# A transformer block in fp32: weighted sums in alternating output rows, and a new order of the pieces on every engine

### What is the reference?

```python
xl = _ln(transpose(x), norm1_w, norm1_b)          # over the 192 channels
xl = roll(xl, (-3, -3)); xw = windows of 49 tokens
q, k, v = split(xw @ qkv_w.T + qkv_b)
attn = softmax(q @ k.T * dh ** -0.5)              # per window and head
out = attn @ v                                    # the weighted sums
out = out @ proj_w.T + proj_b
xl = _ln(roll(out back, (3, 3)), norm2_w, norm2_b)
h = gelu(xl @ fc1_w.T + fc1_b, approximate=False) # 192 -> 768
h = h @ fc2_w.T + fc2_b                           # 768 -> 192
return transpose(h) + shortcut
```

### What was edited?

The weighted sums of one pair of windows are six matmuls with 64 output rows. Before, window by window, they wrote lower, upper, lower rows (heads 0-1, 2-3, 4-5). Now the four of heads 0 to 3 come first and then the two of heads 4-5, of which the second window's goes to the upper rows of its bank, so that lower and upper rows alternate throughout. The rest of the output thus lies in both halves of the bank, and ScalarE and VectorE take it out in two halves each (`o_rest`). The pieces of all engines stand in a new order with new lags (five instead of four at most), `BANK_USES` follows, and ScalarE's list has all Exp pieces together and all Gelu pieces together. Cut from the diff here: the new lists of VectorE and GpSimd, in which the same pieces stand in another order, GpSimd's `residual` with a lag of 5.

```diff
@@ -57,15 +57,15 @@
 
 
 
-BANK_USES = [("qkv", 4, 2, 1), ("fc1", 5, 0, 4), ("qkv", 3, 1, 1), ("pt", 1, 6, 2), ("x2", 0, 3, 3),
-             ("vt", 0, 7, 1), ("x2", 1, 2, 3), ("qkv", 2, 6, 1), ("ln1", 0, 0, 0), ("ln1", 1, 7, 0),
-             ("pt", 2, 3, 2), ("pt", 3, 1, 2), ("fc1", 0, 2, 3), ("s", 0, 6, 1), ("s", 1, 5, 1),
-             ("o", 0, 3, 2), ("o", 1, 1, 2), ("s", 2, 6, 1), ("s", 3, 4, 1), ("fc1", 1, 2, 3),
-             ("fc1", 2, 5, 3), ("pt", 0, 3, 1), ("vt", 1, 0, 1), ("ln2", 0, 1, 2), ("ln2", 1, 3, 2),
-             ("x1", 0, 2, 0), ("x1", 1, 0, 0), ("fc1", 3, 7, 3), ("fc2", 0, 5, 3), ("fc2", 1, 4, 3),
-             ("fc1", 4, 6, 3)]
+BANK_USES = [("o", 0, 5, 3), ("o", 1, 7, 3), ("fc1", 0, 4, 4), ("vt", 1, 0, 2), ("fc1", 1, 1, 4),
+             ("fc1", 2, 6, 4), ("s", 0, 3, 2), ("x1", 0, 2, 1), ("s", 1, 4, 2), ("x1", 1, 0, 1),
+             ("s", 2, 7, 2), ("ln1", 0, 1, 0), ("s", 3, 3, 2), ("ln2", 0, 5, 3), ("ln2", 1, 2, 3),
+             ("qkv", 4, 6, 1), ("fc1", 3, 7, 4), ("vt", 0, 4, 1), ("fc2", 0, 0, 4), ("fc2", 1, 3, 4),
+             ("fc1", 4, 6, 4), ("fc1", 5, 4, 4), ("pt", 0, 7, 2), ("qkv", 3, 5, 1), ("pt", 1, 6, 2),
+             ("ln1", 1, 2, 0), ("x2", 0, 7, 3), ("x2", 1, 4, 3), ("qkv", 2, 6, 1), ("pt", 2, 7, 2),
+             ("pt", 3, 4, 2)]
 BANK_OF = {(n, i): b for n, i, b, lag in BANK_USES}
-LAGS = 4
+LAGS = 5
 
 
 def use_before(name, part, u):
@@ -279,9 +279,9 @@
 
         def last_read(name, i, v):
 
-            if name == "x2":
+            if name in ("x2", "o"):
                 return s_lo[name], v, 3, 2 * i
-            if name in ("x1", "o"):
+            if name == "x1":
                 return s_lo[name], v, 2, i
             if name in ("ln1", "ln2"):
                 return s_norm[name == "ln2"], v, PAIRS, 2 * i + 1
@@ -354,6 +354,14 @@
                 eng.dma_start(nwb[h * CR:(h + 1) * CR, cols + 1:cols + 2],
                               vec[CM:C].rearrange("(p a) -> p a", a=1)).then_inc(loaded, 16)
 
+        def o_rest(t, r0, wi):
+
+            return t[r0:r0 + CR, :].rearrange("p (j i n) -> p i j n", i=2, n=N)[:, wi]
+
+        def o_rest_psum(wi):
+
+            return bank("o", 1)[CR * wi:CR * wi + CR, 0:PAIRS * N].rearrange("p (j n) -> p j n", n=N)
+
         block = ctx.enter_context(nc.Block())
 
 
@@ -491,7 +499,7 @@
 
                     pe.wait_ge(s_split, 4)
                 if j % 2 == 0:
-                    claim(u, [("ln2", j // 2)], (s_lo["o"], 2, 1))
+                    claim(u, [("ln2", j // 2)], (s_lo["o"], 3, 2))
                 ps = ln_chunk("ln2", j)
                 at = TP * tokens_of(j)
                 last = five_tokens(ps, wp, [p[:, at:at + TP] for p in o], CR * (1 - j % 2), o_b[:, at:at + TP])
@@ -572,14 +580,18 @@
                     claim(u, [("o", 0), ("o", 1)], (s_vbd, VMOVES, VMOVES - 1), (s_ptc, PAIRS, 0))
                 else:
                     claim(u, [], (s_ptc, PAIRS, j))
-                for wi in range(2):
-                    w = 2 * j + wi
-                    for p in range(3):
-                        ps = bank("o", p // 2)[WP * (p % 2):WP * (p % 2) + WP, N * w:N * w + N]
-
-                        block, side = (wi, p) if p < 2 else (2, wi)
-                        last = nc.tensor.matmul(ps, vbd[0:KP, wi, j, p, :], pt[:, j, block, N * side:N * side + N],
-                                                start=True, stop=True)
+
+
+                for wi, p in ((0, 0), (0, 1), (1, 0), (1, 1), (0, 2), (1, 2)):
+                    if p < 2:
+                        w = 2 * j + wi
+                        ps = bank("o", 0)[WP * p:WP * p + WP, N * w:N * w + N]
+                    else:
+                        ps = bank("o", 1)[WP * wi:WP * wi + WP, N * j:N * j + N]
+
+                    block, side = (wi, p) if p < 2 else (2, wi)
+                    last = nc.tensor.matmul(ps, vbd[0:KP, wi, j, p, :], pt[:, j, block, N * side:N * side + N],
+                                            start=True, stop=True)
                 if j == PAIRS - 1:
                     last.then_inc(s_pe["o"], 1)
 
@@ -599,77 +611,80 @@
 
             def step(t, k, it):
                 u = units(t)
-                if u[4] is not None:
+                if u[3] is not None:
+                    weighted(u[3], 0)
+                    weighted(u[3], 1)
+                    weighted(u[3], 2)
+                    weighted(u[3], 3)
+                if u[4] is not None:
+                    fc1(u[4], 0)
+                if u[2] is not None:
+                    values(u[2], 2)
+                    values(u[2], 3)
+                if u[4] is not None:
+                    fc1(u[4], 1)
+                    fc1(u[4], 2)
+                if u[2] is not None:
+                    scores(u[2], 0)
+                if u[1] is not None:
+                    x1_channels(u[1], 0)
+                if u[2] is not None:
+                    scores(u[2], 1)
+                if u[1] is not None:
+                    x1_channels(u[1], 1)
+                if u[2] is not None:
+                    scores(u[2], 2)
+                if u[0] is not None:
+                    to_tokens(u[0], k, it, 0)
+                if u[2] is not None:
+                    scores(u[2], 3)
+                if u[3] is not None:
+                    project(u[3], 0)
+                    project(u[3], 1)
+                    project(u[3], 2)
+                if u[1] is not None:
+                    qkv(u[1], 4)
+                if u[3] is not None:
+                    project(u[3], 3)
+                if u[4] is not None:
+                    fc1(u[4], 3)
+                if u[1] is not None:
+                    values(u[1], 0)
+                    values(u[1], 1)
+                if u[4] is not None:
+                    fc2_hi(u[4], 0)
+                    fc2_lo(u[4], 0)
+                    fc2_hi(u[4], 1)
+                    fc2_hi(u[4], 2)
+                    fc2_lo(u[4], 1)
+                    fc1(u[4], 4)
                     fc2_lo(u[4], 2)
-                if u[1] is not None:
-                    qkv(u[1], 4)
-                if u[4] is not None:
                     fc1(u[4], 5)
                     fc2_hi(u[4], 3)
+                if u[2] is not None:
+                    probs_t(u[2], 0)
+                if u[1] is not None:
+                    qkv(u[1], 3)
+                if u[2] is not None:
+                    probs_t(u[2], 1)
+                if u[0] is not None:
+                    to_tokens(u[0], k, it, 1)
+                if u[3] is not None:
+                    x2_channels(u[3], 0)
+                    x2_channels(u[3], 1)
+                if u[4] is not None:
                     fc2_hi(u[4], 4)
-                if u[1] is not None:
-                    qkv(u[1], 3)
-                if u[2] is not None:
-                    probs_t(u[2], 1)
-                if u[4] is not None:
                     fc2_lo(u[4], 3)
-                if u[3] is not None:
-                    x2_channels(u[3], 0)
-                if u[1] is not None:
-                    values(u[1], 0)
-                    values(u[1], 1)
-                if u[4] is not None:
                     fc2_lo(u[4], 4)
-                if u[3] is not None:
-                    x2_channels(u[3], 1)
+                if u[1] is not None:
+                    qkv(u[1], 2)
+                if u[2] is not None:
+                    probs_t(u[2], 2)
                 if u[4] is not None:
                     fc2_hi(u[4], 5)
-                if u[1] is not None:
-                    qkv(u[1], 2)
-                if u[4] is not None:
                     fc2_lo(u[4], 5)
-                if u[0] is not None:
-                    to_tokens(u[0], k, it, 0)
-                    to_tokens(u[0], k, it, 1)
-                if u[2] is not None:
-                    probs_t(u[2], 2)
+                if u[2] is not None:
                     probs_t(u[2], 3)
-                if u[3] is not None:
-                    fc1(u[3], 0)
-                if u[1] is not None:
-                    scores(u[1], 0)
-                    scores(u[1], 1)
-                if u[2] is not None:
-                    weighted(u[2], 0)
-                    weighted(u[2], 1)
-                    weighted(u[2], 2)
-                    weighted(u[2], 3)
-                if u[1] is not None:
-                    scores(u[1], 2)
-                    scores(u[1], 3)
-                if u[3] is not None:
-                    fc1(u[3], 1)
-                    fc1(u[3], 2)
-                if u[1] is not None:
-                    probs_t(u[1], 0)
-                    values(u[1], 2)
-                    values(u[1], 3)
-                if u[2] is not None:
-                    project(u[2], 0)
-                    project(u[2], 1)
-                    project(u[2], 2)
-                    project(u[2], 3)
-                if u[0] is not None:
-                    x1_channels(u[0], 0)
-                    x1_channels(u[0], 1)
```

(285 more changed lines are left out.)

3 lines of the change are left out of this document (1 added, 2 removed).

### What does the profiler show before the change?

How to read it: one execution, slowest core, us unless ns; L and a number is a source line. 1 busy time by engine, 2 the same in 40 slices (tenths; PEclk the granted TensorE clock), 3 DMA queues, 4 the chain that set the end, 5 groups by cost and what they waited for, 6 DMA issues and landing times.

```text
span 3170.9 us, 76849 instructions
## 1 busy us (share of the span) xinstructions
PE 3136.1 (99%) x28076; PEld 3049.5 (96%) x28076; DVE 2500.6 (79%) x7210; ACT 2976.5 (94%) x5498; POOL 1019.4 (32%) x1292
## 2 busy tenths in 40 slices
PE   6999999999999999999999999999999999999998
PEld 6999999999999999999999999999999999999998
DVE  6787788778877887888788778877887788788876
ACT  3999999999999999999999999999999999999997
POOL 1333333333333333333333333333333333333332
PEclk8999999999999999999999999999999999999999
DMA  3112111111211121112111211121121112111211
GB/s 68 30 40 46 38 40 43 43 38 40 43 42 38 40 46 39 38 40 46 38 39 40 46 38 40 42 44 38 40 43 42 38 40 44 42 38 40 46 30 28
DMA packets 458709, 129.30 MB, mean 41 GB/s; under 512 B 392803, under 2 KB 458084, under 8 KB 458340
## 3 DMA queue, kind: packets, MB, share of 16 engines
q1 hardware_dynamic: 455012, 122.71, 18.3%
q10 hardware_dynamic: 3328, 1.68, 0.2%
HBM read 47.20 MB, written 38.54 MB: 27 GB/s over the span
## 4 chain that ended last, share of the span: by engine, by line
PE 98%; DVE 1%; SPq 1%; ACT 0%; issue 0%; POOL 0%; DMA 0%; POOLq 0%; DVEq 0%; ACTq 0%
PE psum L581 8%; PE psum L311 7%; PE psum L313 6%; PE psum L312 6%; PE psum L314 6%; PE psum L315 6%; PE psum L560 6%; PE psum L551 4%; PE psum L540 4%; PE psum L541 4%; PE psum L542 4%; PE psum L552 4%; PE psum L566 4%; PE psum L510 4%; PE psum L321 3%; PE psum L325 3%
## 5 line engine op out<-in xcount | busy, mean ns | idle before, releaser
L1116 POOL TENSOR_TENSOR ve<-mv,eps 98x4 f32<-98x4 f32 x256 | 133.1, 520 | 1821.4 <-DVE mv L916 1821.4
L921 DVE TENSOR_SCALAR xn<-psum,mv,rs 98x192 f32<-98x192 f32 x1024 | 460.9, 472 | 37.8 <-POOL rs L1118 33.6
L727 ACT ACTIVATE hh<-psum,b 128x392 fp32r<-128x392 f32 x768 | 452.6, 590 | 30.8 <-PE psum L552 6.4
L944 DVE TENSOR_TENSOR x_l<-psum,x_h 128x392 fp32r<-128x392 f32 x256 | 140.7, 550 | 396.5 <-ACT x_h L693 396.5
L730 ACT ACTIVATE hf<-psum,b 128x392 f32<-128x392 f32 x768 | 438.0, 589 | 3.1
L910 DVE BATCH_NORM_STATS2 st<-psum 98x6 f32<-98x192 f32 x1024 | 325.7, 349 | 102.6 <-PE psum L487 101.3
L1130 POOL TENSOR_TENSOR pr<-pr,rc 98x294 f32<-98x294 f32 x512 | 372.6, 737 | 56.4 <-DVE rc L991 56.4
L955 DVE TENSOR_TENSOR hl<-hf,hh 128x392 fp32r<-128x392 f32 x640 | 361.9, 566 | 8.3 <-ACT hf L730 8.1
L727 ACT ACT_TABLE_LOAD x253 | 324.6, 1283 | 4.5
L739 ACT ACT_TABLE_LOAD x252 | 323.3, 1283 | 4.5
L311 PE MATMUL psum<-x_h,w_mh 128*128 128x392 f32 x768 | 294.8, 384 | 1.7 <-ACT hf L730 1.2
(11 more groups left out here) (136 smaller groups left out, 10139.7 us busy)
## 6 DMA issues: line engine op xcount, KB each, us to landing
vbd<-vs SPq DMA_DIRECT2D x1024, 36.8 KB
xt<-in_x SPq DMA_DIRECT2D x112, 194.5 KB, 2.7
out<-xt SPq DMA_DIRECT2D x112, 194.5 KB, 2.0
xt<-in_x SPq DMA_DIRECT2D x112, 97.2 KB, 2.4
out<-xt SPq DMA_DIRECT2D x112, 97.2 KB, 2.1
xt<-in_x SPq DMA_DIRECT2D x112, 48.2 KB, 2.2
xt<-in_x SPq DMA_DIRECT2D x256, 0.8 KB, 2.0
xt<-in_x SPq DMA_DIRECT2D x128, 1.5 KB, 2.2
```

The source lines that it names most:

```text
L727: nc.scalar.activation(hh[:, m % HB, :], bank("fc1", m)[:, 0:T], ACT.Gelu, bias=b1[:, m:m + 1]).then_inc(s_hh, 1)
L921: nc.vector.tensor_scalar(xn[ln][:, j // 2, j % 2 * C:j % 2 * C + C], ln_chunk(("ln1", "ln2")[ln], j), mv[ln][:, j, 0:1], rs[ln][:, j:j + ...
```

### How fast was the old version?

| what | value |
|---|---|
| time, median of 3 (lowest to highest) | 3171.6 us (3171.49 to 3172.69) |
| the profiled execution: its own time, its span | 3172.68 us, 3170.9 us |
| TensorE (PE) busy | 3136.1 us, 99% |
| TensorE's weight loads (PEld) busy | 3049.5 us, 96% |
| ScalarE (ACT) busy | 2976.5 us, 94% |
| VectorE (DVE) busy | 2500.6 us, 79% |
| GpSimd (POOL) busy | 1019.4 us, 32% |
| table loads of ScalarE | 505, 1283 ns each, 647.9 us |
| chain of waits that ended last | PE 98%, DVE 1%, SyncE's queue 1% |
| mean granted TensorE clock | 0.996 of full speed |

### What happened to the run time?

The kernel now needs 1.7% less time.

The kernel with the change takes 3116.67 us (median of 4 runs, 3115.57 to 3117.23), against 3171.6 us: a ratio of 0.9826, 95% interval 0.9809 to 0.9843, about 55 us less.

A forecast was written before the change was run, and what follows sets the result against it. TensorE was taken to bound the kernel. Switches and weighted sums save 128 x (0.18 + 0.12) = 38 us, fill and drain cost 7 us: 31 us less, about 3141 us, between 3075 and 3178 us.

The forecast's parts named there:

- TensorE sets the pace, and only what it saves counts: Whole kernel: TensorE is busy for all of the 1000 us, a step taking 24.30 us, 128 steps 3110 us.
- The weighted sums gain 0.12 us a step, an estimate: Weighted sums on TensorE: two more of every six neighbours change output rows and overlap a little, taken as 0.12 us a step.
- Two switches of precision fewer give 0.18 us a step: TensorE, first fp32r matmul behind plain fp32: seven switches a step become five, 2 x 0.09 = 0.18 us less.
- Fill and drain cost 7 us more: Pipeline ends: with fc1 and the weighted sums one unit later, some 7 us more of fill and drain.
- ScalarE's table loads give nothing by themselves: ScalarE: about two table loads a step fewer, 2.57 us, give only slack, since TensorE never waited for it.
- The strongest way to the other side, a wait of TensorE for the copy of the last probabilities: Before the weighted sums: TensorE waits 0.5 us a step for ScalarE's copy, about 3204 us; chance of slower 0.21.

### Why was the prediction right, and where it was wrong?

The forecast was 3141 us with 3075 to 3178 as its range; the time is 3116.67 us. Direction and place were right, but its sum was put together wrongly, one term being too small by a factor of four and another one not there. That it came within 25 us is in part luck: the 0.18 us a step for switches of precision, which did not exist, stood in for half of the 0.34 us by which the weighted sums were taken too small.

- *TensorE sets the pace, and only what it saves counts.* Right for the kernel after: the time went down by 55 us when its step went from 24.29 to 23.86 us, 128 x 0.43 = 55 us. For the kernel before it was not the whole of it, though TensorE shows as busy for 1000 of 1000 us there too. Behind the transposes of the first probabilities its next matmul came 0.094 us after the last transpose, where 0.027 is usual, and in all 81 steps from 600 to 2600 us 0.146 us after the end of a normalisation of VectorE: a wait of 0.07 us a step for a chain over VectorE and GpSimd, which runs beside the weighted sums. In the old order this chain set that stretch of the step, and what TensorE saved in it could not count. In the steps of the new order no such late start shows.
- *The weighted sums gain 0.12 us a step, an estimate.* The mechanism was right, the size was not: they gained 0.46 us (2.00 to 1.54), 59 us over 128 steps. **This is the main cause of the result.** With the rows of the sums put back as they were and all the rest of the change kept, they took 2.00 us again and the kernel 3175.26 us. The step that failed was to count how many neighbours change rows, four of six before and six after, and to conclude from the unchanged pace of 43 ns that little was to be had. With the matmuls in bursts, four of six neighbours changing but both halves of the rows equally full, they took 1.57 us. What counts is the fuller half: 32 of 48 instructions before, 24 after, 58 ns each. The pace of 43 ns was no sign that little overlapped, as 32 x 58 ns over 48 is 39 ns: the instructions of the upper rows, a third of all, already ran beside the others.
- The Trainium skill, "TensorE: Matmul & The Clock Gate", in the table "Why this matters for your kernels", says that matmuls with few output rows run at the same time when their outputs go to different groups of rows. The traces agree: with lower and upper rows in turn, two instructions of 64 rows started in every 59 ns, one every 29 ns, against 39 ns (six in 233 ns) before.
- *Two switches of precision fewer give 0.18 us a step.* Wrong. With the new order alone the step was 0.03 us longer and the time 3175.26 us against 3172.68 of the kernel before in the same session. The 0.27 us in place of 0.18 behind a switch is real, and by the records the matmuls behind the switches took 0.13 us a step less. But more than half of the cost of a switch is only moved: the last transpose or score ahead of it is followed sooner, so three transposes took 0.20 us to the next start where three at the usual 0.08 would take 0.25. That was had seven times a step before and four times after, which gives 0.17 us back. And the new list has four places instead of one where a matmul of 392 columns follows one of 192, at 0.20 us instead of 0.18, three of them new. Adding up the starts of the records by kind gives, new order less old, for the fp32r matmuls +0.01 us and for transposes and scores together +0.03 us, with the weighted sums the same; in the second figure the wait of 0.07 us for VectorE, which the new order took away, is already gained.
- *Fill and drain cost 7 us more.* Wrong: span less 128 steps is 3170.9 - 128 x 24.293 = 61.4 us before and 3115.2 - 128 x 23.865 = 60.5 us after. The extra lag cost nothing that shows.
- *ScalarE's table loads give nothing by themselves.* Right: half of them were gone in the kernel with the new order alone, which was no faster.
- *The strongest way to the other side, a wait of TensorE for the copy of the last probabilities.* It did not come in the steady part (and its own sum for that case, 3204 us, lay outside the range that it gave). A wait did come, but of another engine and in the old order: with the rows changed alone, the kernel took 3172.32 us, no gain, though its weighted sums took 1.54 us. Ahead of the transposes of the first probabilities TensorE then waited 0.34 us a step for VectorE's low part of the output, queued behind a normalisation, and right behind them 0.12 us more than before for the next normalisation. From the start of the weighted sums to the matmul behind those transposes it was 5.20 us in both kernels. With that one piece moved ahead, the kernel took 3133.54 us. The prediction did not ask what the old order would do with the shorter sums, and so took the order for a matter of 0.18 us of its own; it is worth 55 us to the alternation, and nothing without it.

What stays open: the 17 us between 3133.54 us and the kernel after. Some 14 of them are the longer step (23.977 against 23.865 us, 128 times); the rest is within the spread of the runs (3131.46 to 3136.13 us). With the old order and that one piece moved, the matmul behind the transposes of the first probabilities starts 0.39 us after the first of them, where 0.20 us is seen where nothing holds it, and in all 83 steps 0.146 us after the end of VectorE's normalisation, the last reader of its bank. So the trace shows a wait of 0.19 us a step there; a kernel without it was not run. TensorE alone would then need about 23.8 us a step in the old order (an estimate: 23.98 - 0.19), while ScalarE's gaps say that with four table loads it needs about 23.87. Whether two table loads fewer are worth anything is thus not shown either; by these two estimates it could be no more than about 0.1 us a step, and only once that wait is gone.

### What carries over to other kernels?

Where matmuls write only half of the output rows, count the instructions of each half over the whole burst: the fuller half times the cost of one is the time, so fill both alike first, and alternate them for the last few hundredths of a microsecond. A bottleneck that shows as busy all the time can still be waiting, when the modelled ends of its instructions cover the gap: look for a start that keeps one fixed distance behind the end of another engine's instruction in every step. In a pipeline that is balanced to a tenth of a microsecond, a saving on the busiest engine is worth nothing until the next chain is let go; try the saving alone in the old order, and read which engine's list gives it back. And a fixed cost seen at a boundary (here 0.09 us at a change of precision) has to be checked on both sides of it before it is multiplied.

### What did the runs show of the hardware that was not expected?

- Instructions of 64 output rows by 49 columns in fp32 (two for one matmul) went at one per 58 ns in a half of the rows and two per 59 ns with both halves filled, however often the bank changed.
- The halves keep going through bursts: with four instructions of a half in a row the group cost 0.03 us more than with two, and with six 0.15 us more.
- On the way from other matmuls into this group, the start came 0.18 us behind the instruction ahead, whether that was a score (about 0.09 us behind one otherwise) or a transpose, in all the kernels.
- Where a TensorE instruction waited for VectorE to finish reading its bank, it started 0.145 to 0.148 us behind the end of VectorE's instruction in every step of three kernels, and TensorE's busy time showed none or only part of that wait.
